# The first expert bias folded into a row of the first expert weights

**Profiler page.** How to read it: one execution, slowest core, us unless ns; L and a number is a source line. 1 busy time by engine, 2 the same in 40 slices (tenths; PEclk the granted TensorE clock), 3 DMA queues, 4 the chain that set the end, 5 groups by cost and what they waited for, 6 DMA issues and landing times.

```text
span 703.0 us, 14618 instructions
## 1 busy us (share of the span) xinstructions
PE 551.3 (78%) x4066; PEld 445.9 (63%) x4067; DVE 408.1 (58%) x1610; ACT 293.2 (42%) x936; POOL 197.7 (28%) x210
## 2 busy tenths in 40 slices
PE   1689887989751999997388888878989619999990
PEld 1477766767540778876266777766876407887870
DVE  6655756557674455554656457776465653555555
ACT  1265543435301555553156455634444104555540
POOL 1700202152444233334206000214034441333340
PEclk9999966769755999999679679967676558999995
DMA  7208999921211111110405000011000011111115
GB/s 221 60 2 107 133 137 146 117 61 31 48 46 41 43 48 44 49 49 24 149 1 150 2 1 2 13 34 40 8 16 17 27 42 38 51 44 49 52 32 180
DMA packets 72052, 41.38 MB, mean 59 GB/s; under 512 B 21927, under 2 KB 67676, under 8 KB 71876
## 3 DMA queue, kind: packets, MB, share of 16 engines
q1 hardware_dynamic: 67460, 32.24, 24.1%
q0 software_dynamic: 4544, 8.54, 3.5%
HBM read 21.61 MB, written 19.96 MB: 59 GB/s over the span
## 4 chain that ended last, share of the span: by engine, by line
PE 58%; DVE 15%; DMA 8%; SPq 7%; issue 6%; POOL 3%; ACT 2%; DVEq 0%; POOLq 0%; ACTq 0%
PE bank L671 7%; PE bank L433 7%; PE bank L495 6%; SPq L305 6%; PE bank L477 5%; PE bank L660 5%; PE bank L434 5%; PE bank L435 5%; PE bank L457 4%; DMA e_raw<-L_ffn_W 3%; PE bank L653 3%; PE bank L673 2%; DVE xn L972 2%; PE bank L451 2%; DVE x_tokens L885 2%
## 5 line engine op out<-in xcount | busy, mean ns | idle before, releaser
L729 ACT ACTIVATE probs<-bank,negmax 128x128 f32<-128x128 f32 (+1 forms) x256 | 96.9, 384 | 152.0 <-DVE negmax L1079 151.4
L412 POOL DMA_INDIRECT expert_results<-ysb,dest_i x78 | 76.7, 983 | 149.8 <-DVE ysb L1194 148.6
L1079 DVE TENSOR_REDUCE negmax<-bank 128x2 f32<-128x256 f32 (+1 forms) x128 | 59.3, 463 | 100.7 <-PE bank L457 100.6
L401 POOL DMA_INDIRECT routed_rows<-xn,slots x64 | 61.8, 965 | 184.6 <-DVE slots L1022 169.1
L1030 DVE TENSOR_TENSOR hTl<-bank,hTh 128x512 fp32r<-128x512 f32 x78 | 54.0, 692 | 92.6 <-ACT hTh L781 92.6
L671 PE MATMUL bank<-w,hTh 128*128 x312 | 82.0, 341 | 0.6 <-DVE hTl L1030 0.3
L477 PE MATMUL bank<-cst,probs 128*88 128x128 f32 (+1 forms) x384 | 77.5, 321 | 2.2 <-DVE pT L1096 0.8
L774 ACT ACTIVATE work<-bank 128x512 f32<-128x512 f32 x78 | 46.6, 598 | 62.9 <-PE bank L653 61.9
L495 PE MATMUL bank<-pT,v 88*32 88x128 f32 (+1 forms) x768 | 66.1, 317 | 7.1 <-ACT pT L738 6.7
L673 PE MATMUL bank<-w,hTl 128*128 x312 | 68.9, 221 | 0.0
L382 POOL CAST w<-e_raw 128x512 fp32r<-128x512 f32 x32 | 19.1, 626 | 153.5 <-DMA e_raw<-L_ffn_W 153.5
(11 more groups left out here) (174 smaller groups left out, 1294.8 us busy)
## 6 DMA issues: line engine op xcount, KB each, us to landing
routed_rows<-blank SPq DMA_DIRECT2D x3, 2773.5 KB, 24.2
e_raw<-L_ffn_W SPq DMA_DIRECT2D x32, 256.0 KB, 3.1
xin<-routed_rows SPq DMA_DIRECT2D x78, 64.5 KB, 1.8
e_raw<-expert_results SPq DMA_DIRECT2D x8, 256.0 KB, 3.7
work<-expert_results SPq DMA_DIRECT2D x8, 256.0 KB, 5.7
expert_results<-ysb,dest_i POOLq DMA_INDIRECT x78, 2.5
cst<-consts SPq DMA_DIRECT2D x1, 1094.5 KB, 5.2
x_tokens<-x SPq DMA_DIRECT2D x4, 256.0 KB, 5.3
```

What stands on the lines that cost most here:

```text
L401: nc.gpsimd.indirect_dma_start(xs_dram, bass.IndirectOffsetOnAxis(slots[:, 2 * n + b, k:k + 1], 0), xn2[:, n % 4, b, k, :], None).then_inc ...
L412: nc.gpsimd.indirect_dma_start(y_dram, bass.IndirectOffsetOnAxis(dest_i[:, p:p + 1], 0), ysb[:, p, :], None, bounds_check=last_result, oob ...
L729: last = nc.scalar.activation(probs[:, U % 2, hg, 0:kw], bank[U % 3][:, hg * kw:(hg + 1) * kw], ACT.Exp, bias=negmax[:, U % 4, hg:hg + 1], ...
L1079: nc.vector.tensor_reduce(negmax[:, U % 4, :], bank[U % 3][:, 0:2 * kw].rearrange("p (g k) -> p g k", g=2), AX.X, ALU.max, negate=True).th ...
```

**Timings so far.**

| | before |
|---|---|
| median of 3 runs | 698.98 us (692.68 to 707.45) |
| profiled execution: time, span | 704.88 us, 703.0 us |
| mean granted TensorE clock | 0.825 |
| TensorE busy, share of span | 551.3 us, 78% |
| VectorE | 408.1 us, 58% |
| ScalarE | 293.2 us, 42% |
| GpSimd | 197.7 us, 28% |
| chain that ended last, by engine | PE 58%, DVE 15%, DMA 8%, SPq 7% |

**Computes.**

```
xn     = layernorm(x)                          # mean 0 over the 128 channels
logits = xn @ Wr;  top 2 of 8, gates by softmax
for e in range(8):
    hdn = act(xn @ W1[e] + b1[e])              # 128 -> 512; gelu in layer 0, relu in layer 1
    y   = hdn @ W2[e] + b2[e]                  # 512 -> 128
    out = out + gate[:, e] * y
x = x + out
```

**Modification.** The normalized rows have mean 0 over their 128 channels, so the last channel is minus the sum of the other 127. The last row of W1 is therefore subtracted from the other 127 rows, and row 127, now free, holds the bias; the turned rows have a constant 1 there. The bias matmul of the first product goes. Each expert load fetches W1's rows 0 to 126, the bias into row 127, and W1's last row spread over 127 partitions (`e_row`); GpSimd subtracts that before it splits. The copies of the turned rows write 127 partitions, and VectorE sets the constants once at the start. The bias loads at the start keep only the second bias.

```diff
--- before.py
+++ after.py
@@ -145,9 +145,11 @@
         w1 = sb("w1", [P, EXP, 2, HID], F32R)
         w2 = sb("w2", [P, EXP, CH, 2, P], F32R)
 
-        eb_raw = [sb(f"eb_raw{l}", [96, HID + P]) for l in range(2)]
-        eb_part = sb("eb_part", [96, HID + P], BF16)
-        eb = [sb(f"eb{l}", [96, HID + P], BF16) for l in range(2)]
+        e_row = sb("e_row", [P, 2, HID])
+
+        eb_raw = [sb(f"eb_raw{l}", [96, P]) for l in range(2)]
+        eb_part = sb("eb_part", [96, P], BF16)
+        eb = [sb(f"eb{l}", [96, P], BF16) for l in range(2)]
 
         stats = sb("stats", [P, 4, 6])
         mv = sb("mv", [P, 4, 2])
@@ -237,6 +239,7 @@
         prep = sem("dve_prepared")
         wT = sem("weights_transposed")
         wTc = sem("weights_copied")
+        e_diff = sem("expert_first_weights_less_last_row")
         e_hi = sem("expert_weights_hi")
         e_split = sem("expert_weights_split")
         prep_hi = sem("attn_weights_hi")
@@ -292,8 +295,7 @@
 
             for l in range(2):
                 for r in (0, 32, 64):
-                    sp.dma_start(eb_raw[l][r:r + EXP, 0:HID], ins[f"L{l}_ffn_b1"]).then_inc(eb_ld[l], 16)
-                    sp.dma_start(eb_raw[l][r:r + EXP, HID:HID + P], ins[f"L{l}_ffn_b2"]).then_inc(eb_ld[l], 16)
+                    sp.dma_start(eb_raw[l][r:r + EXP, :], ins[f"L{l}_ffn_b2"]).then_inc(eb_ld[l], 16)
 
             def load_expert(l, e):
 
@@ -302,7 +304,10 @@
                     sp.wait_ge(e_split, n - 1)
                 if l == 1 and e < 2:
                     sp.wait_ge(S[0]["comb"], 4 * (2 * e + 2))
-                sp.dma_start(e_raw[:, n % 2, 0:HID], ins[f"L{l}_ffn_W1"][e]).then_inc(e_ld[n % 2], 16)
+                last_row = ins[f"L{l}_ffn_W1"][e, P - 1:P, :]
+                sp.dma_start(e_raw[0:P - 1, n % 2, 0:HID], ins[f"L{l}_ffn_W1"][e, 0:P - 1, :]).then_inc(e_ld[n % 2], 16)
+                sp.dma_start(e_raw[P - 1:P, n % 2, 0:HID], ins[f"L{l}_ffn_b1"][e:e + 1, :]).then_inc(e_ld[n % 2], 16)
+                sp.dma_start(e_row[0:P - 1, n % 2, :], last_row.to_broadcast([P - 1, HID])).then_inc(e_ld[n % 2], 16)
                 sp.dma_start(e_raw[:, n % 2, HID:2 * HID].rearrange("p (k d) -> p k d", k=CH),
                              ins[f"L{l}_ffn_W2"][e].rearrange("(k p) d -> p k d", p=P)).then_inc(e_ld[n % 2], 16)
 
@@ -374,11 +379,14 @@
                 n = l * EXP + e
                 if l == 1 and e == 0:
                     pool.wait_ge(S[0]["g2"], NT)
-                pool.wait_ge(e_ld[n % 2], 32 * (n // 2 + 1))
+                pool.wait_ge(e_ld[n % 2], 64 * (n // 2 + 1))
                 raw = e_raw[:, n % 2, :]
                 jobs = ((w1[:, e, 0, :], w1[:, e, 1, :], raw[:, 0:HID]),
                         (w2[:, e, :, 0, :], w2[:, e, :, 1, :], raw[:, HID:2 * HID].rearrange("p (k d) -> p k d", k=CH)))
-                for hi, _, src in jobs:
+                nc.gpsimd.tensor_tensor(raw[:, 0:HID], raw[:, 0:HID], e_row[:, n % 2, :], ALU.subtract).then_inc(e_diff, 1)
+                for hi, _, src in reversed(jobs):
+                    if src is jobs[0][2]:
+                        pool.wait_ge(e_diff, n + 1)
                     nc.gpsimd.tensor_copy(hi, src).then_inc(e_hi, 1)
                 pool.wait_ge(e_hi, 2 * (n + 1))
                 for hi, lo, src in jobs:
@@ -649,8 +657,7 @@
                         pe.wait_ge(s["act"], i - 1)
                     dst = bank[2 + p][:, :]
                     three(dst, (xTh[:, p, :], xTl[:, p, :]),
-                          [w1[:, bass.ds(e, 1), part, :] for part in range(2)], stop=False)
-                    nc.tensor.matmul(dst, pick[:, bass.ds(e, 1), :], eb[l][:, 0:HID], start=False, stop=True).then_inc(s["g1"], 1)
+                          [w1[:, bass.ds(e, 1), part, :] for part in range(2)]).then_inc(s["g1"], 1)
 
                 def turn_h(i, p, again=True):
                     pe.wait_ge(s["act"], i + 1)
@@ -672,7 +679,7 @@
                                          skip_group_check=True)
                         nc.tensor.matmul(dst, hTl[:, p, at], w2[:, bass.ds(e, 1), c, 0, :], start=False, stop=False,
                                          skip_group_check=True)
-                    nc.tensor.matmul(dst, pick[:, bass.ds(e, 1), :], eb[l][:, HID:HID + P], start=False, stop=True, skip_group_check=True).then_inc(s["g2"], 1)
+                    nc.tensor.matmul(dst, pick[:, bass.ds(e, 1), :], eb[l][:, :], start=False, stop=True, skip_group_check=True).then_inc(s["g2"], 1)
 
                 pe.wait_ge(e_split, EXP * (l + 1))
                 pe.wait_ge(once["ebias"], 4 * l + 4)
@@ -765,7 +772,7 @@
                     act.wait_ge(s["xt"], i + 1)
                     if again:
                         act.wait_ge(s["g1"], i - 1)
-                    nc.scalar.copy(xTh[:, p, :], bank[p][:, 0:P]).then_inc(s["xth"], 1)
+                    nc.scalar.copy(xTh[0:P - 1, p, :], bank[p][0:P - 1, 0:P]).then_inc(s["xth"], 1)
 
                 def activate(i, p, again=True):
                     act.wait_ge(s["g1"], i + 1)
@@ -801,7 +808,10 @@
         @block.vector
         def _(dve):
             nc.vector.memset(blank[:, 0:P], 0.0)
-            nc.vector.memset(blank[:, P:ROW], float(NOWHERE)).then_inc(blank_set, 1)
+            nc.vector.memset(blank[:, P:ROW], float(NOWHERE))
+            nc.vector.memset(e_row[:], 0.0).then_inc(blank_set, 1)
+            nc.vector.memset(xTh[:].bitcast(F32), 1.0)
+            nc.vector.memset(xTl[:].bitcast(F32), 0.0)
             nc.vector.memset(mv[:], 1.0)
             nc.vector.memset(ones_b[:], 1.0)
             nc.vector.memset(v[:].rearrange("p a c h d -> p (a c h d)"), 0.0)
@@ -850,7 +860,7 @@
                 first, second, third = [slice(32 * k, 32 * k + EXP) for k in range(3)]
                 raw, dst = eb_raw[l], eb[l]
                 if stage == 0:
-                    dve.wait_ge(eb_ld[l], 16 * 6)
+                    dve.wait_ge(eb_ld[l], 16 * 3)
                     nc.vector.tensor_copy(dst[first, :], raw[first, :])
                 if stage > 0 or l > 0:
                     dve.wait_ge(once["ebias"], 4 * l + stage)
@@ -1178,7 +1188,7 @@
                 def rows_lo(i, p):
                     dve.wait_ge(s["xth"], i + 1)
                     nc.vector.tensor_copy(dest[:, bass.ds(i, 1)], xin[:, p, P:ROW])
-                    parts_lo(xTl[:, p, :], xTh[:, p, :], bank[p][:, 0:P]).then_inc(s["xtl"], 1)
+                    parts_lo(xTl[0:P - 1, p, :], xTh[0:P - 1, p, :], bank[p][0:P - 1, 0:P]).then_inc(s["xtl"], 1)
 
                 def hidden_lo(i, p):
                     dve.wait_ge(s["hth"], i + 1)
```

**Forecast.** The prediction took TensorE to bound the expert stages and SyncE's queue to carry the waits in layer 0's attention; 18 us gained against 4 us added gave 685 us from 699.0, range 676 to 696.

**Effect.** The kernel now needs 11.6% more time.

| | before | after |
|---|---|---|
| median | 703.76 us (692.68 to 708.51, 10 runs) | 799.99 us (777.92 to 817.54, 10 runs) |
| ratio to the kernel before | | 1.116 (95% interval 1.108 to 1.124) |
| profiled execution: time, span | 704.88 us, 703.0 us | 815.9 us, 814.1 us |
| mean granted TensorE clock | 0.825 | 0.754 |

The kernel became 12% slower where 2% faster was forecast. The ratio is that of undisturbed runs; the profiled execution of the changed kernel is one of its longer ones, so its stages show the loss somewhat larger.

The account below looks back on a forecast made before the run.

Parts of the forecast that it names:

- The step that failed: Layer 0's attention, SyncE's queue: 256 KB more per expert load, at most 2.2 us, taken as 1 us in each of three rounds.
- The strongest way to the other side: Four rounds cost 2.2 us plus GpSimd's 1.25 each, 14 us; late row loads leave expert stages 10 us gain: about 703 us.
- In layer 1 the loads and the subtractions have room: Layer 1: the added expert loads and GpSimd's subtractions were taken to fit; no cost was put on them.
- TensorE sets the pace of the expert stages: Expert stages of both layers, 39 tiles each: TensorE sets the pace, one tile every 2.42 us at full granted clock.
- the bias product is worth 0.22 us a tile: Expert stages: matmuls overlap, so dropping one product saves about 0.22 us a tile, not its recorded 0.39; 78 tiles, 17 us.
- The loop that loads the next rows: Expert stages: nearest other loop, from rows' turn to next rows landed, near 4.0 us of two tiles' 4.4; claimed to hold.
- The gain of 18 us: Both expert stages: 17 us from 78 tiles, plus perhaps 1 us from a few tiles at the lower clock.
- A microsecond for the memsets at the start: Start of the kernel: memsets add a microsecond, counted within the 4 us of added cost.

**Why the prediction was wrong.**

The main cause of the 12%: the change loads the first weights as rows 0 to 126 and spreads their last row over 127 partitions, and a transfer over 127 partitions takes about 10.7 us here, its packets one after another; for 8.5 to 10.6 us of it the next issue on SyncE's queue stands. Two of them lie in each expert load. With 128 rows in both, and the bias row put aside, the kernel took 712.2 us, 1.013 of the kernel before, against 1.116; with each cut into 126 rows and 1 row, nothing else changed, 716.7 us, 1.014. The kernel before with nothing but its load of W1 cut into 127 rows and 1 row took 728.0 us, 1.036. SyncE's queue also holds the stores of layer 0's attention output, so VectorE waited 98.8 us for these stores (0.2 before), and layer 0's attention went from 224 to 335 us in the profiles.

Point by point:

- *The step that failed: "Each expert load now carries 256 KB more, by that rate at most 2.2 us; being fewer and longer packets I take 1 us in each of three such rounds".* The added load was priced by its bytes, at the rate of a blank write that moved 2773.5 KB in 24.2 us. But the rate belongs to the shape of that transfer. The two transfers over 127 partitions took 21 to 22 us in each load. A round from one blank write to the next went from 27.2 to 44.2 us, 17 us more and not 1. The loads ahead of the first store were priced at nothing: the four of them took about 22 us each, and that store came 36 us later. The reduction of the W1 fetch from 128 to 127 rows was not priced at all, since its bytes hardly change.
- *The strongest way to the other side, 703 us, had the right place, but the wrong size.* It named layer 0's loads in SyncE's queue, again by bytes: 14 us where the profile has 111.
- *"In layer 1 the loads and the subtractions have room": wrong for the subtractions.* GpSimd had the time, but VectorE was held. A VectorE comparison of 0.18 us lasted 1.68 us around a subtraction of 1.27 us. With the fetches cut into 126 rows and 1 row, leaving the subtractions out took the kernel from 1.014 to 0.993 of the kernel before (702.0 us), and layer 1's attention from 255.0 to 241.6 us.
- *TensorE sets the pace of the expert stages, and the bias product is worth 0.22 us a tile rather than its record of 0.39: right where it was read.* Two of every four steps from turn to turn went from 2.42 to 2.18 us. The loop that loads the next rows did not become the limit: the wait for rows stayed at 24 us in all.
- *The gain of 18 us was mis-sized.* The two stages gave back 12 us together (105.5 to 99.6 and 106.5 to 100.4). One step of 2.42 us was taken for all, but TensorE's loop body holds four tiles, and the steps around its start are longer: a body took 10.39 us before and 9.85 after, 0.54 less where four times 0.22 would be 0.88. TensorE's idle time where the body starts again grew from 0.14 to 0.48 us and took the difference back.
- *A microsecond for the memsets at the start: about none was seen.* With the fetches cut into 126 rows and 1 row the first projection begins at 16.28 us, before at 16.20.

Left open: with the transfers repaired and the subtraction and the spread row gone, the kernel took 0.990 of the time before and not the 0.983 that 12 us would give. Layer 0's attention stayed 8 us longer in that profile, at the same mean granted clock of 0.80 as before, and no run shows why.

**What to carry to other kernels.**

Before a transfer's price is taken from its bytes, look at how many partitions it covers: here 127 rows took about 10.7 us in which the queue stood, and 128 rows, or 126 and 1, held nothing up. A queue that issues in program order spreads such a wait to all that stands behind it, so ask what else it carries. And work given to an idle engine is not free if another engine's short operations on a chain of waits stretch while it runs: compare the maximum with the median of such a group.

**What the runs showed of the hardware.**

- 254 KB over 127 partitions: the 2 KB packets came one after another, about 10.7 us for all, and the next issue on the same queue stood 8.45 to 10.60 us (14 of 16 cases in layer 0; 3.64 and 3.88 us in the others). Over 128 partitions, or 126, up to 21 and 18 packets were under way at once, and no issue stood while no blank write was under way (0.25 to 0.79 us).
- While that went on, the DMA engines were 0.11 to 0.17 busy, and TensorE, VectorE and ScalarE did nothing for 20 us: a low DMA share does not mean that DMA is not the limit.
- A 128x32 VectorE operation with two SBUF inputs ran up to 1.74 us instead of 0.18 around GpSimd's subtraction of the spread row, and never over 0.48 us without that subtraction in the same kernel.
- With one product gone from TensorE's loop body of four tiles, the idle time at the body's start grew from 0.14 to 0.48 us and took back over a third of what the product was worth.
